# Weight columns 512 to 1023 of the last net applied to both sequences at once, and a new order of calls

### What does this kernel compute?

```python
def _L1_ffn_ref(x, w_gate_up, w_proj):
    wq_gu = ternary_quant(w_gate_up)               # (2048, 256): 1024 gates, 1024 ups
    gu = jnp.einsum('bsd,hd->bsh', x, wq_gu)
    gate, up = jnp.split(gu, 2, axis=-1)
    h = jax.nn.silu(gate) * up
    hn = rms_norm(h)
    wq_p = ternary_quant(w_proj)
    return jnp.einsum('bsh,dh->bsd', hn, wq_p)

x = x + _L0_attn_ref(_layernorm(x), ...)           # per core: x is (2, 256, 256)
x = x + _L0_ffn_ref(_layernorm(x), ...)
x = x + _L1_attn_ref(_layernorm(x), ...)
x = x + _L1_ffn_ref(_layernorm(x), ...)
```

### Which lines change?

Blocks 0 to 3 of the last net stay as they were, one sequence at a time. Blocks 4 to 7 are made for both sequences by one call: TensorE's products have 512 columns, the gates go to one PSUM bank and the ups to another, and silu, product, high part, square, low part and sum of squares work on 128 x 512. To that end the tiles of the two sequences lie side by side. `t_down` stays by sequence, and so do the sums over partitions (`t_sum`). The calls of all engines stand in a new order, in the earlier stages too.

```diff
-        f_sh = [[sb(f"f_sh{b}_{i}", [P, SEQ], F32) for i in range(FR)] for b in range(SQ)]
+        h_sh = [sb(f"h_sh{i}", [P, SQ, SEQ], F32) for i in range(FR)]
+        f_sh = [[h_sh[i][:, b, :] for i in range(FR)] for b in range(SQ)]
...
+        JF = 4
...
+            def j_sum_up(m):
...
+                g.tensor_tensor(h_acc[:], h_acc[:], h_sq[m % 2][:], ALU.add)._wait_ge(j_s2, m - JF + 1).then_inc(j_ac, 1)
...
+            def j_silu(m):
...
+                s.activation(h_sh[m % TR][:], halves(bank[T_BANK[0][m % 2]]), ACT.Silu)._wait_ge(j_z, 2 * (m - JF) + 1).then_inc(j_s, 1)
+            def j_high(m):
+                s.activation(th_hi[:, m, :], h_sh[m % TR][:].rearrange("p b s -> p (b s)"), ACT.Copy)._wait_ge(j_h, m - JF + 1).then_inc(j_hi, 1)
+            def j_square(m):
...
+                s.activation(h_sq[m % 2][:], h_sh[m % TR][:], ACT.Square)._wait_ge(j_h, m - JF + 1).then_inc(j_s2, 1)
...
+            def j_mult(m):
+                dve.wait_ge(j_z, 2 * (m - JF) + 2)
+                v.tensor_tensor(h_sh[m % TR][:], h_sh[m % TR][:], halves(bank[T_BANK[1][m % 2]]), ALU.mult)._wait_ge(j_s, m - JF + 1).then_inc(j_h, 1)
+            def j_low(m):
+                v.tensor_tensor(th_lo[:, m, :], h_sh[m % TR][:].rearrange("p b s -> p (b s)"), f32(th_hi[:, m, :]),
+                                ALU.subtract)._wait_ge(j_hi, m - JF + 1).then_inc(j_lo, 1)
...
+            def j_up(m):
+                if m < JF + 2:
+                    for b in range(SQ):
+                        pe.wait_ge(t_h[b], m - 1)
+                    need, value = ln_lo[4], SQ
+                else:
+                    need, value = j_h, m - JF - 1
+                for n in range(2):
+                    products([(bank[T_BANK[n][m % 2]][:], [(tw[f][:, n * TI + m * P:n * TI + (m + 1) * P], h[:, f, :])
+                                                           for f in range(KT) for h in (n_hi, n_lo)])], True, True, need, value).then_inc(j_z, 1)
```

More of the change, by code:

```diff
@@ L129, in build @@
         t_sh = f_sh
-        t_sq = [[sb(f"t_sq{b}_{i}", [P, SEQ], F32) for i in range(2)] for b in range(SQ)]
-        t_acc = [sb(f"t_acc{b}", [P, SEQ], F32) for b in range(SQ)]
+        h_sq = [sb(f"h_sq{i}", [P, SQ, SEQ], F32) for i in range(2)]
+        h_acc = sb("h_acc", [P, SQ, SEQ], F32)
+        t_sq = [[h_sq[i][:, b, :] for i in range(2)] for b in range(SQ)]
+        t_acc = [h_acc[:, b, :] for b in range(SQ)]
         q_b = [sb(f"q_b{i}", [P, QC], BF16) for i in range(2)]
@@ L526, in t_square @@
                 s.activation(dst[:], t_sh[b][m % TR][:], ACT.Square)._wait_ge(t_h[b], m + 1).then_inc(t_s2[b], 1)
+            def j_silu(m):
+                if m < JF + TR:
+                    for b in range(SQ):
+                        act.wait_ge(t_s2[b], m - TR + 1)
+                        act.wait_ge(t_lo[b], m - TR + 1)
+                else:
+                    act.wait_ge(j_s2, m - TR - JF + 1)
+                    act.wait_ge(j_lo, m - TR - JF + 1)
+                s.activation(h_sh[m % TR][:], halves(bank[T_BANK[0][m % 2]]), ACT.Silu)._wait_ge(j_z, 2 * (m - JF) + 1).then_inc(j_s, 1)
[3 more added lines that the diff above has]
+                if m < JF + 2:
+                    for b in range(SQ):
+                        act.wait_ge(t_ac[b], m - 2)
+                else:
+                    act.wait_ge(j_ac, m - JF - 1)
+                s.activation(h_sq[m % 2][:], h_sh[m % TR][:], ACT.Square)._wait_ge(j_h, m - JF + 1).then_inc(j_s2, 1)
             softplus(0)
@@ L530, in _ @@
             softplus(2)
+            ln_norm_odd(1, 0)
             lookup_high(0)
-            ln_norm_odd(1, 0)
             ln_copy(1, 0)
             gate_tanh(1, 0, 0)
+            lookup_high(1)
+            decay(0, 0)
+            gate_tanh(1, 1, 0)
+            decay(1, 0)
+            gate_tanh(0, 0, 0)
             decay_square(0, 0)
[L536 to L539, removed]
+            ln_norm_odd(1, 1)
+            lookup_high(2)
+            decay_square(1, 0)
             gate_tanh(0, 1, 0)
[L541 to L544, removed]
             multiplier(0)
@@ L547, in _ @@
             ternary_abs(0)
-            gate_tanh(1, 0, 1)
+            lookup_high(3)
             ternary_mean(0, 0)
-            lookup_high(3)
             ternary_abs(1)
             ternary_mean(0, 1)
+            gate_tanh(1, 0, 1)
+            lookup_high(4)
+            gate_tanh(1, 1, 1)
             decay_square(0, 1)
-            gate_tanh(1, 1, 1)
-            lookup_high(4)
+            ternary_mean(1, 0)
             decay_square(1, 1)
-            ternary_mean(1, 0)
-            ln_norm_odd(2, 0)
             gate_tanh(0, 0, 1)
             decay(0, 1)
+            decay(1, 1)
+            lookup_high(5)
+            ln_norm_odd(2, 0)
+            gate_tanh(0, 1, 1)
             ln_copy(2, 0)
-            gate_tanh(0, 1, 1)
-            lookup_high(5)
-            decay(1, 1)
             multiplier(1)
@@ L568, in _ @@
             f_silu(1, 0)
-            f_silu(2, 0)
             f_high(0, 0)
             f_high(1, 0)
+            f_silu(2, 0)
+            f_silu(3, 0)
             lookup_high(7)
-            f_silu(3, 0)
-            ternary_mean(1, 1)
[L575 to L580, removed]
+            f_high(2, 0)
+            ln_norm_odd(2, 1)
+            ln_copy(2, 1)
+            f_silu(4, 0)
+            f_high(3, 0)
+            f_silu(5, 0)
+            f_silu(0, 1)
+            lookup_high(8)
+            ternary_mean(1, 1)
             f_high(4, 0)
-            lookup_high(8)
+            f_silu(1, 1)
             f_high(5, 0)
-            f_silu(0, 1)
             f_high(0, 1)
-            f_silu(1, 1)
+            f_silu(2, 1)
+            f_high(1, 1)
             ternary_out(0)
-            f_high(1, 1)
-            f_silu(2, 1)
+            f_high(2, 1)
             f_silu(3, 1)
-            f_high(2, 1)
+            ternary_abs(2)
+            f_high(3, 1)
             f_silu(4, 1)
-            ternary_abs(2)
+            ternary_mean(2, 0)
             ln_norm_odd(3, 0)
-            f_high(3, 1)
-            f_high(4, 1)
-            ternary_mean(2, 0)
+            f_silu(5, 1)
             ln_copy(3, 0)
-            f_silu(5, 1)
             ternary_mean(2, 1)
             ternary_out(1)
+            f_high(4, 1)
             f_high(5, 1)
@@ L610, in _ @@
             v_copy(0)
+            ln_copy(3, 1)
             pb_copy(0)
-            ln_copy(3, 1)
             ternary_out(2)
+            qk_even(1)
+            ternary_out(3)
             ternary_abs(4)
[L615 to L620, removed]
             s_exp(1, 0)
             s_exp(1, 1)
+            ternary_mean(4, 0)
+            ln_norm_odd(4, 0)
+            ternary_mean(4, 1)
@@ L623, in _ @@
+            v_copy(1)
+            pb_copy(1)
+            ln_copy(4, 0)
+            ternary_abs(5)
             t_silu(0, 0)
-            v_copy(1)
+            ternary_mean(5, 0)
+            t_silu(1, 0)
+            t_square(0, 0)
             t_high(0, 0)
[L626 to L629, removed]
+            ln_norm_odd(4, 1)
+            t_silu(2, 0)
+            ln_copy(4, 1)
+            t_high(1, 0)
             ternary_out(4)
-            t_silu(2, 0)
@@ L649, in _ @@
             t_silu(1, 1)
             t_high(0, 1)
-            t_high(5, 0)
+            t_high(1, 1)
             t_silu(2, 1)
-            t_silu(6, 0)
-            t_square(5, 0)
-            t_high(1, 1)
+            t_square(0, 1)
+            t_square(2, 0)
+            t_high(2, 0)
+            t_silu(3, 1)
             t_high(2, 1)
             t_square(1, 1)
-            t_silu(3, 1)
             t_square(2, 1)
-            t_silu(4, 1)
+            t_high(3, 1)
+            j_silu(4)
@@ L661, in _ @@
             t_square(3, 1)
[L662 to L669, removed]
[L670 to L679 removed]
+            t_high(3, 0)
@@ L681, in _ @@
+            t_square(3, 0)
+            j_silu(5)
+            j_high(4)
+            j_square(4)
+            j_high(5)
+            j_square(5)
+            j_silu(6)
+            ternary_out(5)
+            j_silu(7)
+            j_square(6)
+            j_high(6)
+            j_high(7)
+            j_square(7)
         @block.vector
@@ L911, in _ @@
             softplus(6)
+            softplus(7)
             masks(0, 0)
             masks(0, 1)
-            masks(0, 2)
+            softplus(8)
             ln_stats(1, 0)
-            softplus(7)
             ln_stats(1, 1)
             ln_mean(1, 0)
+            ln_mean(1, 1)
+            masks(0, 2)
+            ln_var(1, 0)
             masks(0, 3)
-            ln_mean(1, 1)
             masks(1, 0)
-            ln_var(1, 0)
             masks(1, 1)
+            ln_norm_even(1, 0)
             masks(1, 2)
-            ln_norm_even(1, 0)
             masks(1, 3)
-            masks(2, 0)
-            softplus(8)
-            masks(2, 1)
             lookup_low(0)
             ln_stats(1, 2)
-            masks(2, 2)
```

(251 more changed lines are left out.)

138 lines of the change are left out of this document (53 added, 85 removed).

### What did one profiled run look like?

One profiled execution on the slowest core, in us unless ns is written; L12 is line 12 of the kernel. 1 busy time (PEld: TensorE's weight loads), 2 busy tenths in 40 slices (PEclk: granted clock), 3 DMA queues, 4 the chain that ended last, 5 costly groups with the idle time before them and its releaser, 6 DMA issues.

```text
span 126.2 us, 2765 instructions; the slowest of 8 cores (124.1 to 126.2 us)
## 1 busy us (share of the span) xinstructions
PE 116.8 (93%) x1014; PEld 86.4 (68%) x1014; DVE 108.6 (86%) x267; ACT 79.6 (63%) x164; POOL 31.3 (25%) x59
## 2 busy tenths in 40 slices
PE   4999997999999999999999997968999999969990
PEld 1334462555576894999995685724889999959980
DVE  2899999999999999699989987795697769996952
ACT  4100599999996263527487288646788896867520
POOL 6703604002100003001311014033000560493630
PEclk9999999999999999999999999999999999999999
DMA  2999999835000000000600400611500000000004
GB/s 48 224 322 257 284 274 168 245 114 166 8 0 0 5 0 0 5 0 3 83 0 0 83 5 0 66 17 10 76 0 0 5 0 0 0 3 5 0 20 146
DMA packets 5293, 8.34 MB, mean 66 GB/s; under 512 B 544, under 2 KB 3616, under 8 KB 5280
## 3 DMA queue, kind: packets, MB, share of 16 engines
q1 hardware_dynamic: 3648, 6.59, 17.4%
q0 software_dynamic: 1632, 1.57, 9.6%
HBM read 9.21 MB, written 0.52 MB: 77 GB/s over the span
## 4 chain that ended last, share of the span: by engine, by line
PE 45%; DVE 28%; DMA 13%; ACT 6%; issue 5%; POOL 1%; DVEq 0%; POOLq 0%
PE bank L1154 27%; PE bank L1191 12%; DMA q_b<-w_gu 7%; DVE mask L790 6%; DMA q_b<-w_pr 4%; ACT q_a L483 2%; DVE th_lo L885 2%; DVE q_a L858 2%; DVE q_a L854 2%; PE bank L1171 2%; DVE q_c L862 2%; PE bank L1244 2%; DVE f_sh L882 2%; PE bank L1313 1%; DMA gate_s<-gate_small 1%
## 5 line engine op out<-in xcount | busy, mean ns | idle before, releaser
L790 DVE TENSOR_SCALAR mask<-idx,entry 128x2048 bf16<-128x2048 int16 (+1 forms) x36 | 24.5, 710 | 0.0
L1191 PE MATMUL bank<-mask,table 128*32 128x512 bf16 (+1 forms) x432 | 24.2, 368 | 0.0
L368 POOL TENSOR_TENSOR ln_rs<-ln_ve,minus_half 128x2 f32<-128x2 f32 x8 | 8.4, 1050 | 60.9 <-DVE ln_ve L770 60.9
L1191 PEld LDWEIGHTS bank<-mask,table 128*32 128x32 bf16 x432 | 10.5, 96 | 11.1 <-issue 1.8
L1154 PE MATMUL bank<-n_hi,tw 128*128 128x256 f32 x64 | 16.8, 299 | 0.0
L1154 PE MATMUL bank<-n_lo,tw 128*128 128x256 f32 x64 | 15.7, 282 | 0.0
L1154 PE MATMUL bank<-n_hi,fw_hi 128*128 128x256 f32 x44 | 12.9, 294 | 0.0
L1154 PE MATMUL bank<-n_hi,fw_lo 128*128 128x256 f32 x44 | 12.4, 283 | 0.0
L1154 PE MATMUL bank<-n_lo,fw_hi 128*128 128x256 f32 x44 | 12.4, 282 | 0.0
L1154 PEld LDWEIGHTS bank<-n_hi,tw 128*128 128x128 f32 x64 | 12.1, 190 | 0.3
L1154 PEld LDWEIGHTS bank<-n_lo,tw 128*128 128x128 f32 x64 | 12.2, 190 | 0.1
(11 more groups left out here) (133 smaller groups left out, 294.9 us busy)
## 6 DMA issues: line engine op xcount, KB each, us to landing
idx<-gu_idx SPq DMA_DIRECT2D x4, 512.0 KB, 8.1
idx<-dn_idx SPq DMA_DIRECT2D x3, 512.0 KB, 4.5
q_b<-w_gu POOLq DMA_DIRECT2D x4, 256.0 KB, 6.9
idx<-gr_idx SPq DMA_DIRECT2D x2, 384.0 KB, 5.9
xr<-L_attn_x SPq DMA_DIRECT2D x2, 256.0 KB, 7.9
q_b<-w_pr POOLq DMA_DIRECT2D x2, 256.0 KB, 5.0
out<-xr SPq DMA_DIRECT2D x4, 128.0 KB, 1.7
qkw<-L_attn_Wq SPq DMA_DIRECT2D x1, 256.0 KB, 4.4
```

Source lines behind the costliest of these rows:

```text
L368: g.tensor_tensor(rs[k][:, tiles(b)], ve[k][:, tiles(b)], minus_half[:], ALU.pow)._wait_ge(ln_ve[k], b + 1).then_inc(ln_rs[k], 1)
L790: ins = v.tensor_scalar(mask[n % MR][:, :, 0:w], idx[l % IR][:, 0:4 * w].rearrange("p (j w) -> p j w", w=w), entry[:, e:e + 1], None, ALU. ...
L1191: last = mm(lookup_bank(l)[j * QUAD:(j + 1) * QUAD, :], table[:, e, k, :], mask[n % MR][:, j, 0:w], start=(e, k) == (0, 0), stop=(e, k) == ...
```

### What were the times without the change?

| | before |
|---|---|
| time, median of 3 runs (lowest to highest) | 128.65 us (127.81 to 128.76) |
| profiled execution: its own time / span of the slowest core | 127.85 us / 126.2 us |
| spans of the eight cores | 124.1 to 126.2 us |
| PE, PEld, DVE, ACT, POOL busy | 116.8, 86.4, 108.6, 79.6, 31.3 us |
| chain that ended last, by engine | PE 45%, DVE 28%, DMA 13%, ACT 6%, issue 5%, POOL 1% |

### What did the forecast say?

TensorE was taken as full from 100 to 110 us, then partly waiting for VectorE's low parts. Filled idle time 1.1 plus cheaper issue 0.5 gave 1.6 us, earlier order about zero: 128.65 - 1.6, about 127.0 us, range 124.6 to 129.6.

### Faster or slower?

The edit cost 2.0% of the run time.

| | before | after |
|---|---|---|
| time, median of 4 runs (lowest to highest) | 128.23 us (127.80 to 128.76) | 130.89 us (130.02 to 132.08) |
| ratio to before (95% interval) | | 1.0198 (1.0153 to 1.0244) |
| profiled execution: time / span of the slowest core | 127.85 / 126.2 us | 130.87 / 129.1 us |
| spans of the eight cores | 124.1 to 126.2 us | 126.3 to 129.1 us |
| PE, PEld, DVE, ACT, POOL busy | 116.8, 86.4, 108.6, 79.6, 31.3 us | 116.1, 83.7, 107.9, 78.6, 32.8 us |

A forecast was written before the change was run, and what follows sets the result against it.

The forecast's parts named there:

- The new order in the earlier nets: All engines' calls ahead of the last net: reordering removes no operation, about zero, spread 2 us either way.
- Weight loads are hidden: TensorE, last net: one 512-column product for two of 256 saves at most 0.9 us over 32 pieces, likelier 0.5 us.
- A joint low part: VectorE, blocks 4 to 7: joint product and low part about 0.7 us each, saving 0.5 us per block, 2 us in all.
- Filling TensorE's idle time: TensorE, 110 to 118 us: idle 1.1 of 8 us waiting for VectorE's low parts; filling that gains 1.1 us.
- The way to the other side: TensorE: sequence 0's 32 issues (3.8 us) no longer fill sequence 1's attention and layer norm; half idle gives 130.6 us.

### Why was the prediction wrong?

The prediction forecast 127.0 us, 1.6 us faster; the kernel takes 130.89 us, against 128.23 us before (ratio 1.0198, 1.0153 to 1.0244).

**The main cause is the new order of the calls, and both of its parts.** With each engine's list cut at the end of the net with looked-up weights, the new order ahead of the cut alone costs 1.24% (0.89 to 1.59), 1.6 us, and the new lists behind it alone, joint calls included, cost 0.93% (0.61 to 1.25), 1.2 us; together that is 1.0218, against 1.0198 for the whole change. The forecast had 0 ahead of the cut and a gain of 1.6 us behind it, so the larger share of the loss lies ahead of the cut and the larger miss of the forecast behind it.

- *The new order in the earlier nets counted as about zero.* This step failed: it cost 1.6 us, inside the spread of 2 us that the prediction gave this term, but not in its sum. The looked-up net ended at 72.9 to 74.7 us instead of 71.9 to 72.3 us. In the mean of the eight cores TensorE waited 0.6 us more on the way there, and the same 694 products took 1.0 us more outside of waits. The most visible part explains little: GpSimd's gate blocks, needed by the first part's gates, moved behind a power that waits for the first layer norm. On one core they ended at 14.6 us instead of 5.6 us and TensorE waited 1.25 us for them there, but a wait of 1.30 us that it had before, for the normalized input of sequence 1, was gone. With the blocks alone made early again the looked-up net ended no earlier (72.8 to 74.7 us on seven cores), and the ratio was 1.0111 (1.0036 to 1.0187), which overlaps that of the whole change. What the 1.0 us pays for stays open.
- *Weight loads are hidden, so joint products save at most 0.9 us of TensorE, likelier 0.5 us.* The mechanism was right and the size somewhat high: a 512-column product starts every 0.23 us and two of 256 columns take 0.24 us, which saves 0.3 us over 32.
- *A joint low part (VectorE's subtraction over 512 columns) takes about 0.7 us, so VectorE saves 2 us.* This term was mis-sized. The product with the ups took 676 ns, as assumed, but the low part took 1141 ns on average on the slowest core, where two halves had taken 2 x 536 ns. The 692 ns row it was priced from reads one operand from PSUM; the low part reads both from SBUF, and it took 0.68 us only where GpSimd's sum of squares did not run beside it (below). Per block 2 x 413 - 676 = 150 ns are saved on the product and 70 ns lost on the low part: about 0.3 us over four blocks instead of 2 us.
- *Filling TensorE's idle time gains 1.1 us.* This step failed. The wait for low parts, 1.1 us on the slowest core, did shrink to 0.4 us, but new waits came up, 0.7 us for the first joint block among them. From the end of the looked-up net to the last output product TensorE's waits grew from 2.2 to 3.5 us in the mean of the eight cores, and on the slowest core of either execution they are 3.5 us.
- *The way to the other side, 130.6 us: blocks of sequence 0 no longer fill TensorE while sequence 1 finishes, and half of 3.8 us becomes idle.* It named a real part of the loss: with the attention of sequence 1 first, 1.3 us of waits were added in the mean core, some of them for the layer norm. But behind the cut the kernel lost only 0.93%, and this time came near the measured one only because the earlier order added 1.24%; that is luck.

How the 0.93% behind the cut splits up stays open too. With the new lists behind it alone, the one execution in which TensorE's granted clock stayed up on all eight cores took 128.24 us, no more than the kernel before (127.64 to 128.46 us beside it). In each of the other five, 128.64 to 129.73 us, it was lower on two to five cores (below).

The width is not shown to cost or to gain: with every joint call split into two calls in the same places the ratio was 1.0157 (1.0090 to 1.0225), not to be told from 1.0198.

### What carries over to other kernels?

A reordered list is a change in its own right: price it by going through each call that moved behind something that waits, and through the waits that go away, too. A conspicuous new wait is no loss by itself: compare all waits, and the time outside of them, up to one point of the computation on every core; here, on one core, a new wait of 1.25 us took the place of one of 1.30 us. Take the duration for a wider operation from a row with the same operands in the same memories, not from one of the same size. To tell two orders apart, cut all lists at one point of the computation; filling places in a mixed list makes a third order, one of which was slower than both parents (1.0323).

### What did the runs show of the hardware that was not expected?

**VectorE's low part and GpSimd's sum.** VectorE's timeline on core 5, after:

```profile
113.21 1.31 DVE L911 TENSOR_TENSOR th_lo<-h_sh,th_hi 128x512 fp32r<-128x512 f32 x1
...
115.05 0.68 DVE L908 TENSOR_TENSOR h_sh<-h_sh,bank 128x512 f32<-128x512 f32 x1
115.65 1.18 DVE L911 TENSOR_TENSOR th_lo<-h_sh,th_hi 128x512 fp32r<-128x512 f32 x1
...
117.78 1.97 DVE L911 TENSOR_TENSOR th_lo<-h_sh,th_hi 128x512 fp32r<-128x512 f32 x2 [0.35 <-ACT th_hi L549]
```

and GpSimd's:

```profile
112.68 1.29 POOL L390 TENSOR_TENSOR h_acc<-h_acc,h_sq 128x512 f32<-128x512 f32 x1 [2.14 <-ACT h_sq L557]
114.56 1.73 POOL L390 TENSOR_TENSOR h_acc<-h_acc,h_sq 128x512 f32<-128x512 f32 x1 [0.58 <-ACT h_sq L557]
117.30 1.30 POOL L390 TENSOR_TENSOR h_acc<-h_acc,h_sq 128x512 f32<-128x512 f32 x1 [1.02 <-ACT h_sq L557]
```

The first three joint low parts run beside a sum; the last starts with none left. On this core the four take 678 ns at least, 1248 in the median and 1371 at most, while the product with a PSUM operand at 115.05 us, beside a sum, takes its usual 0.68 us. All eight cores show the same: the 24 joint low parts beside a sum took 1183 to 1377 ns, the 8 without one 678 to 681 ns, and all 32 joint products 672 to 677 ns. The Trainium skill's page "SBUF — State Buffer", section "Who interferes with whom", says that a VectorE instruction with two SBUF inputs contends with a GpSimd instruction that reads SBUF, and one with at most one such input, outside its 2-port modes (`tensor_tensor` has none), does not. The trace agrees: 1.31 us against 0.68 us. No kernel here was run without the sums, so this is read from the overlap alone.

**TensorE's granted clock at the end.** By stretch, core 4 of the changed kernel (PE, PEld, DVE, ACT, POOL, clock, DMA share, GB/s):

```profile
120.00:122.00 2.00, 1.57 (x14) 1.37 (x13) 1.57 (x2) 0.59 (x2) 0.41 (x1) 1.00 0.00 0
122.00:124.00 2.00, 2.00 (x18) 2.00 (x19) 0.32 (x2) 0.00 (x0) 0.98 (x2) 0.93 0.03 8
124.00:126.00 2.00, 1.88 (x9) 1.58 (x8) 0.96 (x3) 0.00 (x0) 0.41 (x1) 0.50 0.18 60
```

The clock fell from 1.00 to 0.50 (2.4 to 1.2 GHz) with output products left, after waits and the small products of the sums, and products then started every 0.21 us instead of 0.12 us. On the three cores where this happened the way from the last gate or up to the last output product took 8.6 to 8.9 us, on the other five 7.8 us. The page "TensorE: Matmul & The Clock Gate" of the Trainium skill, section "What's actually happening", says that the clock depends on how busy TensorE has recently been; the gaps ahead of the fall fit that, but the other five cores had the same wait of 0.4 us and kept the clock to their last output product, and no run here isolates it. Over the compared runs a mean clock of 0.99 or less was seen on 12 of 24 cores of the changed kernel, on 19 of 48 with the new lists behind the cut alone, on none of 48 with the old lists behind it, and on 3 of 136 of the kernel before beside all these runs. It does not need the new lists, though: with the early calls alone mixed into the lists of before it was seen on 17 of 32 cores, in the profiled execution on four where the clock fell around the wait of 1.8 us at some 63 us. With the new lists behind the cut alone the median span was 126.0 us on the cores above that clock and 126.6 us on the others, against 125.4 us before. So a part of that half's cost seems to have come by way of the clock; this was not tried on its own.
